# Expert results added by DMA into a table of residual rows in memory, instead of gathered and summed on VectorE

**Trace summary.** One profiled execution on the slowest core, in us unless ns is written; L12 is line 12 of the kernel. 1 busy time (PEld: TensorE's weight loads), 2 busy tenths in 40 slices (PEclk: granted clock), 3 DMA queues, 4 the chain that ended last, 5 costly groups with the idle time before them and its releaser, 6 DMA issues.

```text
span 735.2 us, 10948 instructions
## 1 busy us (share of the span) xinstructions
PE 578.6 (79%) x3674; PEld 411.6 (56%) x3678; DVE 491.1 (67%) x1078; ACT 298.8 (41%) x545; POOL 220.8 (30%) x234
## 2 busy tenths in 40 slices
PE   2664687976844869999869998898987679999990
PEld 2543344754622658888435554555544368888880
DVE  5766666686475865686857877777784157777763
ACT  1644231311201212345326664454543656666740
POOL 2832454524346543537620001001014201121210
PEclk9997988988985989999769999999998799999996
DMA  6211010000012200087996423220006467000005
GB/s 184 66 34 43 30 54 1 0 1 0 1 29 57 83 1 1 19 169 166 267 228 103 84 58 80 45 52 2 2 22 233 179 261 299 30 22 30 30 23 185
DMA packets 32733, 58.36 MB, mean 79 GB/s; under 512 B 6822, under 2 KB 24646, under 8 KB 30118
## 3 DMA queue, kind: packets, MB, share of 16 engines
q1 hardware_dynamic: 30422, 52.32, 26.3%
q0 software_dynamic: 1872, 5.13, 2.0%
q10 hardware_dynamic: 384, 0.20, 0.1%
HBM read 41.84 MB, written 15.51 MB: 78 GB/s over the span
## 4 chain that ended last, share of the span: by engine, by line
PE 36%; DVE 10%; issue 3%; ACT 2%; POOL 2%; DMA 2%; SPq 0%; ACTq 0%; POOLq 0%; DVEq 0%
PE bank L797 18%; DVE small L1788 5%; PE bank L1060 4%; PE bank L1037 4%; PE bank L791 3%; PE bank L1010 3%; PE bank L1039 1%; PE bank L1012 1%; ACT PTa L1340 1%; DMA Qs<-mT 1%; PE bank L1077 1%; DMA yt<-results 1%; POOL P3c L2216 1%; POOL rt L2156 1%; DVE XA L1817 0%
## 5 line engine op out<-in xcount | busy, mean ns | idle before, releaser
L1788 DVE TENSOR_REDUCE small<-bank 128x1 f32<-128x256 f32 (+3 forms) x256 | 107.6, 483 | 13.1 <-PE bank L1012 12.1
L1010 PE MATMUL bank<-Ks,Qs 96*128 96x256 bf16 (+3 forms) x256 | 65.7, 324 | 8.3 <-DVE small L1788 5.2
L1037 PE MATMUL bank<-Qs,Ks 99*128 99x512 bf16 (+3 forms) x256 | 61.4, 315 | 12.2 <-issue 8.5
L2064 DVE TENSOR_TENSOR wl<-wall,wh 128x1024 fp32r<-128x1024 f32 x46 | 56.2, 1222 | 21.8 <-ACT wh L1458 19.7
L1340 ACT ACTIVATE PTa<-bank 128x512 f32<-128x512 f32 (+1 forms) x96 | 43.9, 529 | 37.4 <-PE bank L1039 29.1
L1037 PEld LDWEIGHTS bank<-Qs,Ks 99*128 99x128 bf16 x256 | 25.9, 101 | 56.0 <-issue 37.5
L1340 ACT ACTIVATE PTb<-bank 128x512 f32<-128x512 f32 (+1 forms) x96 | 44.0, 529 | 29.5 <-PE bank L1039 25.0
L1012 PE MATMUL bank<-maskb,identb 128*128 128x128 bf16 x256 | 54.8, 232 | 0.0
L1458 ACT CAST wh<-wall 128x1024 fp32r x46 | 48.0, 1044 | 2.1 <-issue 1.1
L1039 PE MATMUL bank<-identb,maskb 128*128 128x128 bf16 x256 | 48.9, 228 | 0.0
L797 PE MATMUL bank<-wall,hT 128*128 x184 | 43.5, 379 | 0.8 <-ACT hT L1473 0.8
(11 more groups left out here) (363 smaller groups left out, 1567.5 us busy)
## 6 DMA issues: line engine op xcount, KB each, us to landing
wall<-e_pack SPq DMA_DIRECT2D x8, 1536.0 KB, 7.9
Qs<-pieces SPq DMA_DIRECT2D x48, 128.0 KB, 5.6
stg<-w_pack SPq DMA_DIRECT2D x18, 256.0 KB, 2.7
pieces<-P SPq DMA_DIRECT2D x9, 512.0 KB, 8.8
wf<-t_pack SPq DMA_DIRECT2D x12, 256.0 KB, 2.7
Ks<-pieces SPq DMA_DIRECT2D x8, 384.0 KB, 5.1
sorted_rows<-blank SPq DMA_DIRECT2D x1, 2944.0 KB, 13.7
Ks<-pieces SPq DMA_DIRECT2D x8, 256.0 KB, 4.0
```

What stands on the lines that cost most here:

```text
L1010: nc.tensor.matmul(banks[b][:, o:o + w], Q[0:96, h, i * P:(i + 1) * P], K[0:96, h, 0:w], start=True, stop=False)
L1037: nc.tensor.matmul(banks[b][:, o:o + w], K[0:99, h, j * P:(j + 1) * P], Q[0:99, h, j * P:CH], start=True, stop=False)
L1788: last = nc.vector.tensor_reduce(mxv[:, i, h:h + 1], banks[b][:, o:o + w], AX.X, ALU.max, negate=True)
L2064: nc.vector.tensor_tensor(weight_part("l", i, half), wall[:, bass.ds(place + half * KC * EI, KC * EI)], weight_part("h", i, half).bitcast( ...
```

**Timings so far.**

- time before, median of 3: 745.04 us (743.73 to 745.86)
- profiled execution, its own time: 737.04 us
- its span: 735.2 us
- mean granted TensorE clock: 0.911
- PE busy: 578.6 us (79%)
- DVE busy: 491.1 us (67%)
- ACT busy: 298.8 us (41%)
- GpSimd (POOL) busy: 220.8 us (30%)
- queue q1 (hardware), share of 16 DMA engines: 26.3%
- queue q0 (software, GpSimd's), share: 2.0%

**Task.**

```python
def _moe(x_flat, Wr, Wg, Wu, Wd):                 # 8 experts, INTER = 512, TOP_K = 2
    logits = x_flat @ Wr.T
    top_logits, top_idx = jax.lax.top_k(logits, TOP_K)
    probs = jax.nn.softmax(top_logits, axis=-1)
    cw = jnp.zeros((T, NUM_EXPERTS), x_flat.dtype)
    cw = cw.at[jnp.arange(T)[:, None], top_idx].add(probs)
    hg = jnp.einsum('eih,th->eti', Wg, x_flat)
    hu = jnp.einsum('eih,th->eti', Wu, x_flat)
    y = jnp.einsum('ehi,eti->eth', Wd, jax.nn.silu(hg) * hu)
    return jnp.einsum('eth,te->th', y, cw)
...
x = residual + h @ Wo.T
residual = x
moe_out = _moe(_rmsnorm(x, w_ln2).reshape(-1, hid), Wr, Wg, Wu, Wd).reshape(b, s, hid)
return residual + moe_out
```

**Patch.** The table `results` has one area of 1,024 token rows (and the padding rows). Before the first scatter GpSimd's queue writes the residual rows `X` into it, in two transfers of 512 KB. Both choices of a token carry the same row number, and every scatter adds to what the table holds. Since an adding scatter must not overlap another, each waits until the one before has landed (`s_res`, one semaphore for all), and the first until the residual rows have. The loads of `yt`, the sums on VectorE and the stores from `X` are gone; SyncE copies the table to the output from memory to memory in two transfers of 512 KB, with four rows (4 KB) to a piece.

```diff
--- before.py
+++ after.py
@@ -242,8 +242,6 @@
                      for n in ns] + [("xgc", [BLOCKS - XGA - NT, ROW], F32)], xt_at)
         assert o <= mlp_at
         moe.update(m)
-        m, _ = plan([("yt", [2, NT, D], F32)], region + 4608)
-        moe.update(m)
         m, _ = plan([("ys", [NYS, D], F32)], xa_at)
         moe.update(m)
         m, _ = plan([("A3h", [KC, CH], F32R), ("A3l", [KC, CH], F32R)], region + 4608)
@@ -290,7 +288,7 @@
 
         banks = [ctx.enter_context(nc.psum_tensor(f"bank{i}", [P, CH], F32)) for i in range(8)]
         pieces = nc.dram_tensor("pieces", [4, 4, 3, P, CH], BF16).ap()
-        results = nc.dram_tensor("results", [(2 * NT + BLOCKS) * P, D], F32).ap()
+        results = nc.dram_tensor("results", [(NT + BLOCKS) * P, D], F32).ap()
         sorted_rows = nc.dram_tensor("sorted_rows", [BLOCKS * P, ROW], F32).ap()
 
 
@@ -308,8 +306,8 @@
         s_put = [sem("first_choice_rows_put"), sem("second_choice_rows_put")]
         s_wb = [sem(f"expert_weights{i}_loaded") for i in range(NE)]
         s_xg = [sem(f"sorted_rows{i}_loaded") for i in range(len(XG_PARTS))]
-        s_res = [sem(f"block_result{i}_put") for i in range(NYS)]
-        s_yt = [sem(f"results{i}_loaded") for i in range(NT // 2)]
+        s_base = sem("residual_rows_written")
+        s_res = sem("block_results_added")
         dve_chain = tally("dve_chain")
         act_chain = tally("act_chain")
         pool_chain = tally("pool_chain")
@@ -374,7 +372,6 @@
         bhid = tally("block_hidden")
         bht = tally("block_hidden_turned")
         by = tally("block_result")
-        summed = tally("output_summed")
 
 
         units = [("ff", c) for c in range(NC)] + [("sw", c) for c in range(NC)]
@@ -600,7 +597,6 @@
                 ORDER.append(("bw", i + 1, 1))
             ORDER += [("dn", i - 1), ("ht", i)]
         ORDER.append(("dn", BLOCKS - 1))
-        ORDER += [("sum", h) for h in range(NT // 2)]
 
         def spare(c, i):
 
@@ -756,19 +752,11 @@
             sp.wait_ge(*mm.upto(("wout", 3, 1)))
             sorted_part(1)
             sorted_part(2)
-            for i in range(NYS):
-                sp.wait_ge(s_res[i], 16 * ((BLOCKS - 1 - i) // NYS + 1))
-            for h in range(NT // 2):
-                for j in range(2):
-                    r0 = (j * NT + 2 * h) * P
-                    sp.dma_start(moe["yt"][:, j, 2 * h:2 * h + 2, :], results[r0:r0 + 2 * P, :].rearrange("(t p) d -> p t d", p=P))\
-                        .then_inc(s_yt[h], 16)
-            for h in range(NT // 2):
-                sp.wait_ge(*summed.upto(h))
-                c, t0 = h // 2, h % 2 * 2 * P
-                sp.dma_start(out[c, t0:t0 + 2 * P, :].rearrange("(t p) d -> p t d", p=P), X[:, 2 * h:2 * h + 2, :])\
+            sp.wait_ge(s_res, 16 * BLOCKS)
+            for c in range(NC):
+                sp.dma_start(out[c].rearrange("(p t) d -> p t d", p=P), results[c * CH:(c + 1) * CH, :].rearrange("(p t) d -> p t d", p=P))\
                     .then_inc(s_out, 16)
-            sp.wait_ge(s_out, 16 * (NT // 2))
+            sp.wait_ge(s_out, 16 * NC)
 
 
         @block.tensor
@@ -2068,19 +2056,9 @@
                     i = it[1]
                     dve.wait_ge(*mm.upto(("dn", i)))
                     if i >= NYS:
-                        dve.wait_ge(s_res[i % NYS], 16 * (i // NYS))
+                        dve.wait_ge(s_res, 16 * (i - NYS + 1))
                     nc.vector.tensor_scalar(moe["ys"][:, i % NYS, :], banks[5 + 2 * (i % 2)][:, 0:D],
                                             block_rows_of(i)[:, D:D + 1], None, ALU.mult).then_inc(*by.tick(i))
-                elif op == "sum":
-
-                    h = it[1]
-                    x = X[:, 2 * h:2 * h + 2, :]
-                    for pr in range(2):
-                        dve.wait_ge(*dproj.upto(("wout", 2 + h // 2, pr)))
-                    dve.wait_ge(s_yt[h], 32)
-                    link(nc.vector.tensor_tensor(x, x, moe["yt"][:, 0, 2 * h:2 * h + 2, :], ALU.add))
-                    nc.vector.tensor_tensor(x, x, moe["yt"][:, 1, 2 * h:2 * h + 2, :], ALU.add).then_inc(*summed.tick(h))
-
 
         @block.gpsimd
         def _(pool):
@@ -2204,7 +2182,7 @@
                     nc.gpsimd.memset(L1["blank"][:], 0.0).then_inc(*blank_set.tick("zero"))
                     nc.gpsimd.memset(L1["spare"][:], 0.0).then_inc(*blank_set.tick("shares"))
                     pool.wait_ge(*blank_set.upto("shares"))
-                    nc.gpsimd.iota(L1["spare"][:, :, 1].bitcast(I32), [[P, BLOCKS]], base=2 * NT * P, channel_multiplier=1)\
+                    nc.gpsimd.iota(L1["spare"][:, :, 1].bitcast(I32), [[P, BLOCKS]], base=NT * P, channel_multiplier=1)\
                         .then_inc(*blank_set.tick("rows"))
                     nc.gpsimd.iota(rows[:, :, D + 1].bitcast(I32), [[P, NT]], base=0, channel_multiplier=1)\
                         .then_inc(*blank_set.tick("tokens"))
@@ -2232,9 +2210,6 @@
                         nc.gpsimd.tensor_scalar(rows[:, :, D], L1["share"][:, 1, :], 1.0, 0.0, ALU.mult, ALU.add)\
                             .then_inc(*blank_set.tick("share"))
                         pool.wait_ge(*blank_set.upto("share"))
-                        nc.gpsimd.iota(rows[:, :, D + 1].bitcast(I32), [[P, NT]], base=NT * P, channel_multiplier=1)\
-                            .then_inc(*blank_set.tick("second"))
-                        pool.wait_ge(*blank_set.upto("second"))
                     for g in range(NT):
                         nc.gpsimd.indirect_dma_start(
                             sorted_rows, bass.IndirectOffsetOnAxis(ap=L1["slot_i"][:, j, g:g + 1], axis=0), rows[:, g, :], None,
@@ -2242,11 +2217,22 @@
                 elif op == "dn":
 
                     i = it[1]
+                    if i == 0:
+                        for c in range(NC):
+                            for pr in range(2):
+                                pool.wait_ge(*dproj.upto(("wout", 2 + c, pr)))
+                            nc.gpsimd.dma_start(results[c * CH:(c + 1) * CH, :].rearrange("(t p) d -> p t d", p=P), X[:, c * TPC:(c + 1) * TPC, :])\
+                                .then_inc(s_base, 16)
                     pool.wait_ge(*by.upto(i))
                     pool.wait_ge(s_xg[rows_part(i)], 16)
+                    if i == 0:
+                        pool.wait_ge(s_base, 16 * NC)
+                    else:
+                        pool.wait_ge(s_res, 16 * i)
                     nc.gpsimd.indirect_dma_start(
                         results, bass.IndirectOffsetOnAxis(ap=block_rows_of(i)[:, D + 1:D + 2].bitcast(U32), axis=0),
-                        moe["ys"][:, i % NYS, :], None, bounds_check=(2 * NT + BLOCKS) * P - 1, oob_is_err=True).then_inc(s_res[i % NYS], 16)
+                        moe["ys"][:, i % NYS, :], None, bounds_check=(NT + BLOCKS) * P - 1, oob_is_err=True,
+                        compute_op=ALU.add).then_inc(s_res, 16)
 
 
 def pack_inputs(inp):
```

**After the run.** New time over old: 1.0046, so close to no change.

| | before | after |
|---|---|---|
| median of 42 runs each | 744.91 us (737.97 to 750.2) | 748.49 us (739.99 to 757.14) |
| ratio | | 1.0046 (95% interval 1.0029 to 1.0062) |
| span of the profiled execution | 735.2 us | 745.6 us |
| first `ys` tile to last `ys` tile (starts) | 110.7 us | 110.7 us |
| last `ys` tile (start) to the end | 16.8 us | 20.2 us |

The kernel became 3.4 us slower by the ratio, which leaves out the runs of each kernel that lie more than 1.5% above its fastest (with all runs the means give 3.8 us). The two profiled executions differ by 10.4 us, but 7.0 of that lie ahead of the first result tile (607.66 against 614.65). The profiled execution of the kernel before was one of its quick ones (737.04 us, 7.9 under its median), that of the kernel after was not (747.45, 1.0 under). The block loop takes the same time in both.

A forecast was written before the change was run, and what follows sets the result against it. TensorE's 5.15 us per block hides the scatters, so the tail after the last block result sets the end. The copy saves 6.1 us, scatters give back 2.1: about 4 us faster, 741.0 us, range 738.0 to 747.0.

The forecast's parts named there:

- The copy: After the last scatter lands: a 1 MB memory-to-memory copy, estimated at 7 us, replaces 13.1 us, taking 6 off.
- The adding scatter: Each scatter, start to landing: guessed at 3.5 us, against 2.42 for a plain one, because it must read its rows first.
- the later landing of the last scatter: End of the scatter chain: the last scatter starts at 720.7 and lands at 724.2, 2.1 us later than before.
- a late landing of the residual rows' write is caught up behind the block loop: Start of block loop: residual rows final at 602.3, first scatter due at 608.9; lateness caught up, four result tiles in hand.
- The other side that the forecast named: Scatter chain: adding scatters of 5 us, period 5.8, span 13 us longer, 758 us; slower by over 0.3% given 0.2.

**Why the prediction was wrong.**

Three words are used throughout: the period is the time from one scatter's start to the next one's, the lag of a scatter is the time from the start of its result tile to its own start, and the tail runs from the start of the last result tile to the end of the program.

Main cause of the outcome, 3.4 us slower by the ratio 1.0046: the adding scatters, each of which has to wait for the landing of the one before, form a chain that starts late and has a period almost equal to that of a block (5.09 against 5.15 us). So the last one lands 14.3 us after the start of the last result tile (739.66 less 725.35) instead of 3.7. That is 10.6 us more, and the copy from memory to memory gives back only 7.2.

**The copy was foreseen well.** The forecast put 7 us from the last landing to the end instead of 13.1. It took 5.9 (739.66 to 745.6).

**The adding scatter was foreseen well when nothing else runs.** The guess was 3.5 us; the last ones took 3.7. The forecast charged 2.1 us for the later landing of the last scatter and so came to 4 us faster. With the chain level with the tiles that sum holds: when the weights of the last three experts were not loaded, the last landing came 6.4 us after the last tile's start, 2.7 more than before, and the kernel took 0.9928 of the time before (0.9897 to 0.9959), some 5 us faster. In the changed kernel itself the 2.1 us were 10.6.

**The step that failed is that a late landing of the residual rows' write is caught up behind the block loop.** It had two parts, and both were wrong.

- How late. The residual rows were final at 609.8 us and landed only at 621.9. Their second write took 11.5 us, beside 6.5 MB of loads that SyncE's queue issues from 607.9 on, and the first scatter, beside the same loads, took 7.8 us. The second scatter started 11.6 us after its tile (631.40 less 619.79), where 1.3 us is the rule. With the loads held back until the residual rows had landed, those landed in 3.4 us, but the first scatter then took 11.2 us, and the kernel stayed slow at 1.0058 (1.0022 to 1.0093). With 4.5 of the 6.5 MB not loaded the residual rows landed in 4.2 us and the fourth scatter had a lag of 1.2 us, the rule again.
- How much is caught up. The forecast reckoned 3.5 + 0.8 = 4.3 us against 5.15 of a block, 0.85 us a block and so over 18 us in the loop. The intervals were 4.6 to 4.9 us at first and then mostly 5.0 to 5.5: from the fifth scatter (645.57) to the nineteenth (716.89) they averaged 5.09 us, 0.05 under a block. Of the 11.6 us of lag 9.6 were left at the nineteenth scatter (716.89 against its tile's start at 707.29). The last two tiles come faster, 4.6 and 3.2 us apart, so the last scatter's lag was 10.6 us (735.90 less 725.35).

**Why it stayed at the block's period.** As the chain drew nearer to its tiles, the scatter instructions came to start under VectorE's 1.22 us subtractions of the weights, and took up to 2.19 us instead of 1.54. Two of these subtractions recur in every block at fixed places, and the chain came to rest against the second: the more of it was left, the longer the instruction took, and with 0.7 us of it left an instruction took 0.6 us more, so that the period of the last, undisturbed scatters, 4.5 us, became 5.1, nearly the block's. With the subtractions cut to 8 of 1,024 columns all instructions past the third took 1.54 us, the intervals averaged 4.73 us, and the kernel took 0.9959 (0.9927 to 0.9991). So about 6 of the 10.6 us depend on this (tail 14.0 instead of 20.2 us). The kernel with the loads held back came to rest at the same place, a lag of 9.6 to 9.9 us. The Trainium skill, page "SBUF — State Buffer", section "Who interferes with whom", says that a VectorE instruction with two inputs in SBUF contends with a GpSimd instruction that reads SBUF, and the trace agrees for a scatter that takes its row numbers from there: up to 0.65 us.

**The alternatives.** Neither the wait for the scatter before nor the adding is costly alone. With plain scatters under the same waits the period was 3.3 us, a lag of 9.0 us was made up by the seventh scatter and the kernel took 0.9898 (0.9829 to 0.9967). With adding scatters into two tables in turn, the backlog was gone by the sixth, and it took 0.9917 (0.9877 to 0.9957); that kernel leaves out adding the second table to the first. The other side that the forecast named, a chained period above a block's, would give 758 us; the period came out just below, and the loss was kept rather than built up.

The tail explains the times in all kernels: the difference of the tail from the 16.8 us before is +3.4 us after, +4.7 with the loads held back, -7.2 with plain scatters, -6.2 with two tables, -2.8 with the short subtractions and -4.6 without the loads. The ratios, of some 745 us, give +3.4, +4.3, -7.6, -6.2, -3.1 and -5.4.

What stays open: how the lag would divide between the residual write and the first scatters if only one of them met the loads, and what makes single intervals longer (5.67 us in the changed kernel, 6.15 with short subtractions). A version with the full loads and a chain that keeps level was not tried.

**What to carry to other kernels.**

When work becomes a chain in which each step waits for the landing of the one before, compare its period with that of the loop it hides behind, and ask separately how late it starts and how many microseconds per round it can make up; a backlog that is never worked off is paid in full at the end, where nothing hides it. Take the period from a busy loop, not from a quiet stretch: 4.5 us at the end were 5.1 us in the loop. Look too at what else is issued at the moment the chain begins. Here, holding the loads back until the first transfer had landed only moved the collision to the next one. Two chains on separate targets worked off the backlog in five steps, but what it costs to join the two targets again was not measured.

**What the runs showed of the hardware.**

- An adding scatter of 128 rows of 1 KB took 3.7 us from start to landing in the quiet tail, a plain one 2.42 us. Its instruction took 1.54 us, that of a plain one 0.97. The software queue's packets, from 590 us to the end, were 1,104 for 23 plain scatters (48 each) and 3,456 for 23 adding ones and a write of 512 rows (128 each, if that write has one packet for a row).
- A copy of 1 MB from memory to memory in pieces of 4 KB, in two transfers, took 5.9 us from release to the end of the program, each transfer 4.4 us from issue to landing.
- Two transfers of GpSimd's queue that met several large loads of SyncE's queue took about three times as long: 11.5 us instead of 3.4 for 512 KB, and 11.2 instead of 3.7 for an adding scatter of 128 KB.
- The instructions of adding scatters, from the fourth on, took 1.54 us when they began beside VectorE instructions with one input in PSUM, and up to 2.19 us when they began under a subtraction with both inputs in SBUF. A subtraction that began while the scatter instruction was running, 1.0 us after its start, did not lengthen it (1.54 us).
